# Toeplitz tiles loaded whole to 128 partitions on two queues, and the cosine from ScalarE

**Profiler page.** The page is one execution under the profiler, slowest core; times in us unless marked ns, Lnnn a source line. Parts: engine busy times, 40 slices in busy tenths (PEclk is TensorE's granted clock), DMA queues, the critical chain, the costliest instruction groups (busy, mean ns, idle before and its releaser), DMA issues.

```text
span 398.9 us, 6066 instructions; the slowest of 8 cores (391.6 to 398.9 us)
## 1 busy us (share of the span) xinstructions
PE 353.4 (89%) x2020; PEld 237.8 (60%) x2020; DVE 198.5 (50%) x584; ACT 184.9 (46%) x543; POOL 147.8 (37%) x263
## 2 busy tenths in 40 slices
PE   0124489999999999998999999999999999999995
PEld 0123355445444444376787777777777778777773
DVE  4953232344555543567676776767676764002001
ACT  3002021176888887354676657555766664000000
POOL 5877000167565635086427171717263000000000
PEclk9996569999999999999999999999999999999999
DMA  7838786999985402305422314060608794000000
GB/s 188 261 95 172 157 221 218 278 289 327 330 272 201 180 15 76 136 5 208 105 107 73 141 30 183 2 212 1 212 2 262 277 324 194 0 0 28 0 0 26
DMA packets 22144, 57.90 MB, mean 145 GB/s; under 512 B 2433, under 2 KB 11458, under 8 KB 19554
## 3 DMA queue, kind: packets, MB, share of 16 engines
q1 hardware_dynamic: 15890, 36.99, 30.6%
q0 software_dynamic: 5600, 19.43, 14.2%
q10 hardware_dynamic: 624, 1.10, 1.0%
HBM read 56.91 MB, written 0.61 MB: 144 GB/s over the span
## 4 chain that ended last, share of the span: by engine, by line
PE 52%; DVE 0%; issue 0%
PE bank L872 14%; PE bank L858 13%; PE bank L834 12%; PE bank L843 6%; PE bank L860 3%; PE bank L844 2%; PE bank L814 1%; PE bank L880 0%; PE bank L822 0%; DVE x L1055 0%; DVE sm_t L1040 0%; DVE rden_t L1038 0%
## 5 line engine op out<-in xcount | busy, mean ns | idle before, releaser
L789 PE MATMUL bank<-wqkv,keys 128*128 128x512 f32 x192 | 86.1, 593 | 0.6 <-ACT keys L377 0.6
L951 ACT ACTIVATE sm_t<-sm_t,nm_t 128x544 f32<-128x544 f32 x64 | 47.9, 748 | 51.0 <-DVE nm_t L1033 50.6
L858 PE MATMUL bank<-pt_t,wqkv 128*128 128x128 f32 x512 | 67.7, 276 | 0.0
L834 PE MATMUL bank<-keys,q 128*128 128x512 f32 x128 | 66.2, 600 | 0.0
L733 POOL COPY keys<-wqkv 128x256 f32 x112 | 43.1, 434 | 58.1 <-issue 58.1
L858 PEld LDWEIGHTS bank<-pt_t,wqkv 128*128 128x128 f32 x512 | 62.2, 192 | 0.8
L959 ACT ACTIVATE pt_t<-bank 128x512 f32<-128x512 f32 x64 | 37.6, 588 | 42.2 <-PE bank L844 39.6
L789 PEld LDWEIGHTS bank<-wqkv,keys 128*128 128x128 f32 x192 | 34.8, 191 | 36.1 <-issue 36.1
L872 PE MATMUL bank<-wqkv,q 128*128 128x512 f32 x128 | 55.6, 595 | 0.0
L843 PEld LDWEIGHTS bank<-ident,sm_t 128*128 128x128 f32 x256 | 31.4, 141 | 36.5 <-issue 23.6
L872 PEld LDWEIGHTS bank<-wqkv,q 128*128 128x128 f32 x128 | 39.4, 309 | 15.7 <-DVE q L1046 0.8
(11 more groups left out here) (153 smaller groups left out, 454.1 us busy)
## 6 DMA issues: line engine op xcount, KB each, us to landing
wqkv<-in_wqkv SPq DMA_DIRECT2D x11, 1024.0 KB, 11.3
wqkv<-in_k_pages SPq DMA_DIRECT2D x8, 1024.0 KB
wqkv<-in_wo SPq DMA_DIRECT2D x8, 1024.0 KB, 11.8
q<-kpad SPq DMA_DIRECT2D x4, 576.0 KB, 9.9
wqkv<-kpad SPq DMA_DIRECT2D x4, 576.0 KB, 10.5
wqkv<-in_wqkv ACTq DMA_DIRECT2D x1, 1024.0 KB
wqkv<-in_wb_t SPq DMA_DIRECT2D x1, 1024.0 KB, 10.9
keys<-in_xr SPq DMA_DIRECT2D x1, 512.0 KB, 5.0
```

The costliest lines, as they stand in the source:

```text
L789: last = pe.matmul(pJ[u % len(pJ)].rearrange("p g d -> p (g d)"), m.x2t[:, t, c], weights[:, n % W_RING, c], start=(c == 0), stop=(c == LC ...
L834: pe.matmul(pS[i % 2][:], q_of(b, g), kg[b % K_RING][:, :, g], start=True, stop=True).then_inc(scored, 1)
L858: pe.matmul(out, vg[:, b % 2, c, D * g:D * (g + 1)], pt[:, j, P * c:P * (c + 1)], start=(c == 0), stop=False)
L951: act.activation(sm[:, i % 3], sm[:, i % 3], ACT.Exp, bias=nm[:, i % 3:i % 3 + 1], scale=SCALE, accum_out=den[:, i % 4:i % 4 + 1]).then_in ...
```

**Old kernel.**

- time, median of 3 runs (lowest to highest): 399.98 us (399.62 to 400.92)
- the profiled execution: time, span of its slowest core: 400.77 us, 398.9 us
- spans of all cores: 391.6 to 398.9 us
- granted TensorE clock by core: 0.969 to 0.987
- busy, share of the span: PE, DVE, ACT, POOL: 89%, 50%, 46%, 37%
- Toeplitz loads: 8, of 576 KB each (page, part 6)
- copies by VectorE, ScalarE: 6 of 1.22 us, 2 of 1.91 us

**Computes.**

```python
# layer 0: x = x + y
dt = exp(log_dt);  A = -exp(log_A_real) + 1j * A_imag;  dtA = A * dt[:, None]
Ct = C * (exp(dtA) - 1) / A
K  = 2 * einsum('hn,hnl->hl', Ct, exp(dtA[:, :, None] * arange(512))).real   # 32 kernels of 512 lags
y  = causal_convolution(u, K) + u * D[:, None];  y = y * (arange(512) < length)
# layer 1: x = x + x @ base_weight.T + bias + per-batch low-rank adapter
# layer 2: x = x + attention(x), q/k/v projections, RMS norm, rotary, paged cache of 512 keys, 32 heads on 8
# layer 3: x = x + per-batch 32 x 32 mixing of the channels
```

**Modification.** The tiles are loaded whole, 128 partitions with 512 columns (1 MB each), and the copies are gone. The loads are shared out between the DMA queues of SyncE (tiles 0, 2, 4, 6) and of ScalarE (1, 3, 5, 7), with the stores of the second round put between them. The cosine is no longer made from a second reduced angle: ScalarE takes the absolute value of the angle, and then Sin with scale -1 and bias pi/2.

```diff
-    n_toep = CG * (L + HP)
+    n_toep = CG * L
     toep_src = [bass.AP(tensor=io["kpad"], offset=CG * g * (PADK + L) + 1,
-                        ap=[[1, HP], [PADK + L, CG], [1, L + HP]]) for g in range(NG)]
+                        ap=[[1, P], [PADK + L, CG], [1, L]]) for g in range(NG)]
+    def load_toep(eng, g):
+        f = g // (NG // 2)
+        if g % (NG // 2) < 2:
+            eng.wait_ge(pad_stored, 16)
+            eng.wait_ge(k_stored[f], 64)
+        if g >= RING:
+            eng.wait_ge(conv_done, g - RING + 1)
+        eng.dma_start(toep[g % RING], toep_src[g]).then_inc(toep_in[g % RING], 16)
     def sync(sp):
...
         store_kernels(sp, 0, 0)
-        sp.wait_ge(k_stored[0], 64)
-        for g in range(NG // 2):
-            load_toep(g)
-        sp.wait_ge(k_stored[1], 64)
-        for g in range(NG // 2, NG):
-            load_toep(g)
+        load_toep(sp, 0)
+        load_toep(sp, 2)
+        store_kernels(sp, 1, 0)
+        load_toep(sp, 4)
+        load_toep(sp, 6)
     def gpsimd(pool):
...
+        pool.memset(half_pi, HALF_PI).then_inc(half_pi_set, 1)
-    def spread_kernels(eng, copy, g):
-        eng.wait_ge(toep_in[g % RING], 16 * (g // RING + 1))
-        copy(toep[g % RING][HP:P, :, 0:L], toep[g % RING][0:HP, :, HP:L + HP]).then_inc(spread[by_dve(g)], 1)
     def scalar(act):
...
         def waves(f):
-            act.wait_ge(angle_ready, 2 * f + 2)
-            act.activation(trig[:, f], red[:, f], ACT.Sin).then_inc(trig_ready, 1)
+            act.wait_ge(angle_ready, f + 1)
+            act.activation(red[:, f, 0], red[:, f, 1], ACT.Abs).then_inc(abs_ready, 1)
+            act.activation(trig[:, f, 1], red[:, f, 1], ACT.Sin).then_inc(trig_ready, 1)
+            act.wait_ge(abs_ready, f + 1)
+            act.activation(trig[:, f, 0], red[:, f, 0], ACT.Sin, scale=-1.0, bias=half_pi).then_inc(trig_ready, 1)
+        act.wait_ge(half_pi_set, 1)
         waves(0)
         store_kernels(act, 0, 1)
         waves(1)
-        for j in range(2):
-            store_kernels(act, 1, j)
+        load_toep(act, 1)
+        load_toep(act, 3)
...
         act.activation(rope_t, rope_r, ACT.Sin).then_inc(rope_trig, 1)
-        spread(ACT_SPREADS[0])
+        store_kernels(act, 1, 1)
+        load_toep(act, 5)
         act.wait_ge(at_turned, 1)
         act.activation(a_t.rearrange("p c n -> p (c n)"), p_at[:], ACT.Copy).then_inc(at_ready, 1)
-        spread(ACT_SPREADS[1])
+        load_toep(act, 7)
     def vector(dve):
...
             ts(r, r, PI_IN, -PI_IN, ALU.min, ALU.max).then_inc(angle_ready, 1)
-            dve.wait_ge(angle_ready, 2 * f + 1)
-            link(ts(t, r, HALF_PI, -TWO_PI, ALU.is_gt, ALU.mult))
-            link(stt(out=t, in0=t, scalar=HALF_PI, in1=r, op0=ALU.add, op1=ALU.add))
-            ts(t, t, PI_IN, -PI_IN, ALU.min, ALU.max).then_inc(angle_ready, 1)
...
-        for g in range(NG // 2 + 1):
-            if by_dve(g):
-                spread(g)
         finish_x1(0)
-        spread(6)
-        spread(7)
     def tensor(pe):
...
         def convolve(g):
-            pe.wait_ge(spread[by_dve(g)], sum(by_dve(n) == by_dve(g) for n in range(g + 1)))
+            pe.wait_ge(toep_in[g % RING], 16 * (g // RING + 1))
```

More of the change, by code:

```diff
@@ L52 @@
 NH = HK // GH
-ACT_SPREADS = 2, 5
 EARLY = 2
@@ L70 @@
 RING = 7
-HP = P // 2
 INTS = {"conv_len": 1, "seq_tok": NT, "seq_len": B, "pages": B * NPP, "v_pages": B * KC, "lora": 1, "cond": NT}
@@ L171, in phase_front @@
     thr, at = scratch(late, at, 1)
+    half_pi, at = scratch(late, at, 1)
     keep, at = scratch(late, at, P)
@@ L194, in phase_front @@
     lora_in, rows_in, norm_in = sem("lora_in"), sem("rows_in"), sem("norm_in")
+    half_pi_set, abs_ready = sem("half_pi_set"), sem("abs_ready")
     zeros_set, xr_ready, wb_ready, pad_stored = sem("zeros_set"), sem("xr_ready"), sem("wb_ready"), sem("pad_stored")
@@ L197, in phase_front @@
     toep_in = [sem(f"toep_in{r}") for r in range(RING)]
-    spread = [sem("spread_by_act"), sem("spread_by_dve")]
-    by_dve = lambda g: g not in ACT_SPREADS
     exps_ready, magarg_ready, mag_ready, angle_ready, trig_ready = (sem(n) for n in (
@@ L235, in sync @@
         sp.dma_start(norm_w, io["norm_w"].unsqueeze(0).broadcast_to([P, 2, D])).then_inc(norm_in, 16)
[L236 to L240, removed]
-        store_kernels(sp, 0, 0)
-        sp.wait_ge(k_stored[0], 64)
-        for g in range(NG // 2):
-            load_toep(g)
-        sp.wait_ge(k_stored[1], 64)
-        for g in range(NG // 2, NG):
-            load_toep(g)
+        store_kernels(sp, 0, 0)
+        load_toep(sp, 0)
[3 more added lines that the diff above has]
+        load_toep(sp, 6)
         for n in range(1, EARLY):
@@ L359, in scalar @@
         waves(1)
-        for j in range(2):
-            store_kernels(act, 1, j)
-        spread = lambda g: spread_kernels(act, lambda o, i: act.activation(o, i, ACT.Copy), g)
+        load_toep(act, 1)
+        load_toep(act, 3)
         def leave_x1t(k):
@@ L427, in weights @@
             dve.wait_ge(mag_ready, 1)
-            dve.wait_ge(trig_ready, f + 1)
+            dve.wait_ge(trig_ready, 2 * f + 2)
             link(tt(e, e, wide(mag[:, f], [P, 2, HH, NL], 1), ALU.mult))
@@ L493, in add_bias @@
             tt(x2[:, k], pz[k][:], bias, ALU.add).then_inc(x2_ready, 1)
-        spread = lambda g: spread_kernels(dve, dve.tensor_copy, g)
-        for g in range(NG // 2 + 1):
-            if by_dve(g):
-                spread(g)
         dve.wait_ge(keep_ready, 1)
```

**Effect.** The edit cost 2.8% of the run time.

The changed kernel took 411.38 us (410.40 to 411.93, 4 runs) against 400.45 us for the kernel before beside it: a ratio of 1.0283, 95% interval 1.0242 to 1.0323, or 10.9 us slower.

What follows compares the result with a forecast made beforehand. Tile bytes were taken to bound the front stage: 11 us more transfers, less about 3 for weights and 2 to 3 for copies and cosine, left 5; less one hidden, plus half for clock: 4.5 over 399.98, so 404.5 us, range 398 to 411.

Steps and rivals of the forecast that it cites:

- The tiles' transfers bound the front stage, and a microsecond there is one of the kernel: Front stage: bytes of the 4.7 MB of tiles, not issue, set the pace; each microsecond there counts fully in kernel time.
- The stores of the second round sit on the same queues behind the first half's loads: Between the tile halves: the second half waits for stores queued behind the first half's loads, up to 12.0 us.
- Two queues and full partitions lift the rate to 270 GB/s, so 31 us of transfers, 11 more than now, and 3 less with the weights out of the way: Tile loads in the front stage: 8.4 MB at 270 GB/s, 31 us, 11 more than before; about 3 us given back.
- What was to be given back: Front stage: about 3 us by weights pushed behind the last tiles, 2 to 3 us by copies and cosine.
- The 367 GB/s that was held up as the upper bound: Rate other loads reached at 15 us; at it all 8.4 MB of tiles would need 23 us against some 20.
- About 3 us is given back because the weights are pushed behind the last tiles: End of the tile loads: weights sharing the DMA engines can move behind the last tiles, saving about 3 us.
- 2 to 3 us by copies and cosine: Front stage: saves the last copy with hand-over, 1.9 us, and about 1 us of VectorE's cosine work before the first loads.
- The chain behind the last convolution hides one: Between last convolution and projections: the chain there hides 1 us of the remaining 5 us loss.
- Half a microsecond for the clock: TensorE in the front stage: longer waits may delay its return to 2.4 GHz, costing about half a microsecond.
- The strongest way to the other side: Tile loads at 350 GB/s or more: only 3 to 4 us more transfers, cancelled by savings, 398.5 us; faster overall 0.22.

**Why the prediction had the direction and missed the size.**

The main cause: 1.8 times the bytes of tiles came at a rate only about 1.1 times as high. On the slowest core the DMA engines were busy with tiles, and with 1.3 MB of weights among the last of them, for 40 us where it had been 27.5 (224 and 263 GB/s in the two halves of the tiles, 201 and 234 before), and TensorE waited 24.4 us for tiles where it had waited 13.5. With half of the bytes in the same arrangement the kernel took 391.34 and 396.44 us instead of 411.38. With whole tiles in four other arrangements (one queue; one queue with the stores behind; two queues with the stores ahead; weights behind) it took 405 to 410 us, 1.3 to 2.3% or 5 to 9 us above the kernel before beside each run. So most of the 10.9 us comes with the whole tiles, whichever way they are queued. That the changed kernel's own way costs the rest is likely, but not shown: the intervals of three of those runs (up to 1.0254, 1.0259 and 1.0294) reach into that of the change (from 1.0242).

Point by point:

- "The tiles' transfers bound the front stage, and a microsecond there is one of the kernel": right. Half tiles with their copies on two queues took 1.002 of the time before, and the last convolution and the projections after it are both 11.6 us later in the changed kernel, against 10.9 us in the time.
- "The stores of the second round sit on the same queues behind the first half's loads": misread. In the kernel before they were issued on ScalarE's queue and the tiles on SyncE's; the wait of 12.0 us for them was real. It was the change that put them behind whole tiles, and the wait became 16.2 us.
- "Two queues and full partitions lift the rate to 270 GB/s, so 31 us of transfers, 11 more than now, and 3 less with the weights out of the way": this is the term that failed. It forecast 8 us more for tiles and weights together, and on the slowest core it was 12.5. The two halves averaged 245 GB/s there, which is 4 us more than 270 would have needed for the same 9.8 MB. The rate was one number for all cores, but the two cores of a pair did not load at one rate: core 1 had 251 and 289 GB/s, core 0 beside it 213 and 201, and in another run a core went from 189 to 396 when its neighbour had finished. In each pair the slower core was the one with the lower rate. The Trainium skill, HBM Reference, Specifications, says that the two cores of a domain share its bandwidth and that each gets about the 358 GB/s share when both stream. The trace agrees that a pair shares something, but not on the figure: from other arrays cores 0 and 1 had 372 and 376 GB/s at once, and from the tiles' array 464 to 490 together.
- The rate is not the whole of it. Core 1 loaded its tiles and weights at 269 GB/s, just as forecast (17.5 us at 243 and 18.7 at 294), so in 36.2 us where it had been 27.7, and still spanned 402.8 us instead of 392.1. What was to be given back did not come there either.
- The same term missed what is read. The tiles are rows 4 bytes apart in an array of 80 KB. From distinct rows of another array, with everything else as it was, the slowest core had 279 and 323 GB/s and the kernel took 405.04 us; with odd start addresses as well, 405.00. The 367 GB/s that was held up as the upper bound came from other arrays.
- "About 3 us is given back because the weights are pushed behind the last tiles": wrong, they were not. They stand behind tile 6 on SyncE's queue, but tiles 5 and 7 are on ScalarE's, and the two queues advance together. When the weights were issued after the last convolution, the kernel took 405.88 and 407.12 us and tile 6 was there 2.9 us earlier. So the size was about right, but the change did not do it. The Trainium skill, DMA: Bandwidth & Descriptors, Queues, rings and completion order, says that each DMA engine takes turns between the queues that have work; the tiles that land in pairs here (0 with 1, 2 with 3) agree with it.
- "2 to 3 us by copies and cosine": the copy at the end, 1.2 us with its hand-over 1.9, is gone. The cosine gave nothing in round 0: the table load of Sin, 1.28 us, moved into the chain, and VectorE went on at 12.46 us instead of 12.33. No run changed the cosine alone, but with half of the bytes and the same cosine the kernel was below the kernel before, so it cannot cost much.
- "The chain behind the last convolution hides one": it hides nothing. From the last convolution to the projections it took 11.89 us before and after.
- "Half a microsecond for the clock": too little. TensorE waits 5.9, 6.2, 10.1 and 2.2 us for tiles. It is granted half of its clock from 34 us, as before, but still has it when the last tiles are there, where before it was back at full clock by 58 us. From tile 6 to the last convolution it needs 4.6 us, where 2.9 were measured at full clock.
- The strongest way to the other side, tiles at 350 GB/s and more, exists, but for longer than 2 us only on a core whose neighbour is not loading tiles beside it.

**What to carry to other kernels.**

A copy between partitions that takes bytes off a saturated DMA path is cheap: here eight copies of 1.2 to 1.9 us spared 3.7 MB, and without them the kernel lost 11 us, of which 5 to 9 whichever way the tiles were queued. A rate read from a trace holds for its source and for what the neighbouring core does at that moment; take the slowest core's rate from the stretch and the array in question. What is queued on a second queue is no longer behind what stands on the first.

**What was not expected of the hardware.**

- Two neighbouring cores that load the same kind of data at once do not share evenly: 213 against 251 GB/s, then 201 against 289, on cores 0 and 1, and likewise one slow and one fast core in each of the four pairs, with spans of 408.6 and 402.8, 405.4 and 399.2, 407.4 and 401.9, 408.1 and 402.4 us. The slow core of each pair is the one whose first tiles began to arrive later, by about 2 us. In the kernel before the pairs differed by nearly as much (4.7 to 5.4 us against 5.5 to 6.2), so the uneven share is not what made the change slower.
- The tiles' array gave a pair of cores 427 to 436 GB/s together with half tiles and 464 to 490 with whole ones (28 to 34 us), while other arrays gave cores 0 and 1 748 GB/s at 14 to 16 us. So what the tiles ran against goes with their array, and is not all that the pair can move.
- Rows that overlap in a small DRAM array are read more slowly (213 and 201 GB/s on the slowest core) than distinct rows of the same size (279 and 323), while a start 4 bytes off for each row made little difference (269 and 294). Overlap, the array's small size, its place and the stores just before were not told apart.
- A half tile into 64 partitions moved mostly at 200 to 240 GB/s, whatever the neighbour did: at 233 and 259 on core 1 while core 0 stood still, and at 195 on core 0 while core 1 did. A whole tile into 128 partitions reached 396 alone. Full partitions did lift the rate, but on the core that sets the time hardly as long as its neighbour was loading too.
